# Written-out layers, norms joined with the stages behind them, and a re-staged third block

### What is the reference?

```python
# block 1, two layers: attention over 1024 tokens, 2 heads of 64, then a gated feed-forward part
xl = ln(x) * g1 + b1n
q, k, v = rotary(xl @ wq + bq), rotary(xl @ wk + bk), xl @ wv + bv
x = x + softmax(q @ k.T / 8) @ v @ wo
h = (ln(x) * g2 + b2n) @ w1 + b1
x = x + (h * sigmoid(1.702 * h)) @ w2
# block 2, two layers: window attention, 8 heads of 64, windows of 64 tokens that look one window back
h = shift_token(x)                       # upper half of the features from the token before
q, k, v = split(h @ wqkv); q, k = xpos(l2norm(q) * qs), xpos(l2norm(k) * ks)
x = x + local_softmax(8 * q @ k.T, mask) @ v @ wo
a, g = split((ln(shift_token(x)) * lg + lb) @ w1 + b1)
x = x + (a * gelu(g)) @ w2 + b2
# block 3: 16 heads of 8 over 128 tokens back, mixed by a gate with attention over pooled latents
local = local_attention(split(x @ qkv_w + qkv_b)); remote = latent_attention(x) @ rout_w + rout_b
gate = sigmoid(local @ gl_w + remote @ gr_w)
x = (gate * local + (1 - gate) * remote) @ out_w + out_b
# block 4: 64 experts of width 32; scores are sorted per expert, summed in groups of 64, the best 512 groups kept
```

### Which lines change?

The two hardware loops over layers become Python loops, so each layer's instructions are written out. `layer_norm` takes a `Stage`: the stage behind the norm then runs in the norm's block, its lists appended to those of each engine, and the scalings of chunks 2 and 3 are placed among that stage's first units. This is done for A1, A4, F4 and G1; the load of weights for a next layer, the shift and GpSimd's tables are left out where no layer follows. F3 goes into the block of F2. In the last layer's F4, GpSimd fills the value and maximum tiles of block 3 (fills that stood in G1); G1's masking of the queries moves from GpSimd to VectorE and ScalarE. G4 takes each chunk through in turn. In block 4 the group sums are spread by 16 transposes into PSUM in place of a transfer through DRAM, and the ranking compares from there.

```diff
-        def layer_norm(tag, src, dst, gain=None, bias=None, loads=None, shift=False, add=None, shifted=None):
+        def layer_norm(tag, src, dst, gain=None, bias=None, loads=None, shift=False, add=None, shifted=None, then=None):
...
                         average(3)
-                        for c in range(1, NCH):
-                            distribute(c)
+                        distribute(1)
+                        if then is not None:
+                            then.multiply(pe, scaled if gain is None else normed, distribute)
+                        else:
+                            distribute(2)
+                            distribute(3)
...
+                        scale(1)
+                        if then is not None:
+                            then.combine(dve, scale)
+                        else:
+                            scale(2)
+                            scale(3)
...
-            with nc.Fori(0, LAYERS) as l:
-                layer_norm("n1", H, XL, g1[:, 0:1], b1n[:, 0:1])
-
+            for l in range(LAYERS):
...
+                        layer_norm("n1", H, XL, g1[:, 0:1], b1n[:, 0:1],
+                                   then=Stage(g, fetch, side, multiply, activate, combine))
...
+                        def project(c):
+                            pe.wait_ge(exped, NG - 1 + c // 2)
+                            pe.wait_ge(normed, 4 * c + 4)
+                            for j, w in enumerate(weights):
+                                last = pe.matmul(bank[c], w, Q[:, j, cs(c)], start=(j == 0), stop=(j == len(weights) - 1), skip_group_check=True)
+                            last.then_inc(summed, 1)
+
                         scores(0)
                         scores(1)
                         for n in range(NG + 1):
                             if n + 2 < NG:
                                 scores(n + 2)
+                            if n >= NG - 1:
+                                project(n - NG + 1)
                             if n >= 2:
                                 mix(n - 2)
                             if n:
                                 turn(n - 1)
+                        project(2)
                         mix(NG - 1)
+                        project(3)
...
+                    def clean(pool):
+                        for c in range(NCH):
+                            pool.memset(VM[:, 4 * c:4 * c + 4, :], 0.0).then_inc(tabled, 1)
+                        pool.wait_ge(tabled, NCH)
+                        for h in range(4):
+                            e = (h + 2) % 4
+                            pool.memset(VM[:, :, h * P:(h + 1) * P].rearrange("p n (q d) -> p n q d", q=4)[:, :, :, e * GH:(e + 1) * GH], 1.0)
+                        pool.memset(MT[:, :, SEQ:SEQ + P], 0.0)
...
+                    layer_norm("n4", H, XL, lg[:, 0:1], lb[:, 0:1], shift=True,
+                               then=Stage(g, fetch, side if more else clean, multiply, activate, combine))
...
+                def fetch(sp):
+                    for d, s in parts:
+                        sp.dma_start(d, s).then_inc(loaded, 16)
+                    sp.wait_ge(loaded, LOADED)
+
+                def multiply(pe, ready, distribute):
+                    pe.wait_ge(loaded, LOADED)
+                    for c in range(NCH):
...
+                            if c == 0:
+                                distribute(2 + i)
...
+                def combine(dve, scale):
+                    scale(2)
+                    scale(3)
+                    dve.memset(KM[:, :, :, 0:P], 0.0)
+                    dve.memset(QM[:, :, T:T + P], 0.0)
+                    dve.wait_ge(loaded, LOADED)
...
+                layer_norm("n5", X, XL, add=H, then=Stage(g, fetch, None, multiply, activate, combine))
...
                     for c in range(NCH):
-                        dve.wait_ge(rem_rdy, c + 1)
-                        dve.tensor_scalar(R[:, cs(c)], bank[c], brout[:, 0:1], None, ALU.add).then_inc(rem, 1)
-                    dve.wait_ge(rem, NCH)
-                    for c in range(NCH):
-                        dve.tensor_tensor(D[:, cs(c)], LT[:, cs(c)], R[:, cs(c)], ALU.subtract).then_inc(diff, 1)
...
+                        dve.wait_ge(rem, c + 1)
+                        dve.scalar_tensor_tensor(out=D[:, cs(c)], in0=LT[:, cs(c)], scalar=brout[:, 0:1], in1=bank[c],
+                                                 op0=ALU.subtract, op1=ALU.subtract).then_inc(diff, 1)
...
-                    pe.wait_ge(summed, 1)
-                    pe.transpose(psb[0:NT, 0, 0:P], G[:], ident[:]).then_inc(turned_g, 1)
+                    pe.wait_ge(gated, NU - 3)
+                    pe.wait_ge(summed, 2)
+                    for n in range(NT):
+                        last = pe.transpose(Gb[:, n * P:(n + 1) * P], Gc[:, n:n + 1].broadcast_to([P, P]), ident[:])
+                    last.then_inc(spread, 1)
                     unit(NU - 1)
```

More of the change, by code:

```diff
@@ L1 @@
+from collections import namedtuple
 from contextlib import ExitStack
@@ L144, in _ @@
                             sp.wait_ge(loaded, loads(sp, loaded))
+                    if then is not None:
+                        @block.sync
+                        def _(sp):
+                            then.fetch(sp)
+                        if then.side is not None:
+                            @block.gpsimd
+                            def _(pool):
+                                then.side(pool)
                     @block.tensor
@@ L208, in _, with finish @@
                         root(1)
-                        if gain is not None:
+                        def finish(c):
+                            act.wait_ge(scaled, c + 1)
+                            act.activation(dst[:, cs(c)], dst[:, cs(c)], ACT.Identity, bias=bias).then_inc(normed, 1)
+                        if then is not None:
+                            then.activate(act, finish)
+                        elif gain is not None:
                             for c in range(NCH):
-                                act.wait_ge(scaled, c + 1)
-                                act.activation(dst[:, cs(c)], dst[:, cs(c)], ACT.Identity, bias=bias).then_inc(normed, 1)
+                                finish(c)
                         if shifted is not None:
@@ L253, in _ @@
                         invert(1)
-                        for c in range(1, NCH):
-                            scale(c)
-                clear(g)
+                        scale(1)
+                        if then is not None:
+                            then.combine(dve, scale)
+                        else:
+                            scale(2)
+                            scale(3)
+                clear(g + then.flags if then is not None else g)
         def project_add(tag, weights, sources, dst):
@@ L970, in _, with side @@
                                         rest(n - 1)
+                                    if c == 0:
+                                        scale(2 + h)
                             rest(2 * NCH - 1)
-                        @block.gpsimd
-                        def _(pool):
+                        def side(pool):
                             for n in range(2 * NCH):
@@ L996, in build, with fetch, side, multiply @@
                     project_add("A3", [wo[:]], [att], H)
-                layer_norm("n2", H, XL, g2[:, 0:1], b2n[:, 0:1])
-                g = loaded, hid_rdy, scaled, sig_rdy, hid_out, sum_rdy, added, tabled = sems("A4", "loaded hid_rdy scaled sig_rdy hid_out sum_rdy added tabled", st)
-                with ExitStack() as sa, nc.Block() as block:
+                g = loaded, hid_rdy, sloped, sig_rdy, hid_out, sum_rdy, added, tabled = sems("A4", "loaded hid_rdy sloped sig_rdy hid_out sum_rdy added tabled", st)
+                with ExitStack() as sa:
                     sg = sb("A_sg", [P, 2, CH], stack=sa)
                     hb = sb("A_hb", [P, 2, CH], stack=sa)
[L1006 to L1011, removed]
+                    def fetch(sp):
+                        if l + 1 < LAYERS:
+                            sp.wait_ge(loaded, issue(sp, loaded, attention_weights(l + 1)))
+                    def side(pool):
                         rope_tables(pool, tabled)
-                    @block.tensor
-                    def _(pe):
+                    def multiply(pe, ready, distribute):
                         def down(u):
@@ L1028, in _, with activate @@
                         down(4 * NCH - 1)
-                    @block.scalar
-                    def _(act):
-                        act.wait_ge(scaled, 1)
+                    def activate(act, finish):
+                        act.activation(warm[:], eps[:, 0:1], ACT.Sigmoid)
+                        finish(0)
+                        act.wait_ge(sloped, 1)
                         for u in range(4 * NCH):
@@ L1038, in _, with combine @@
                                            scale=1.702).then_inc(sig_rdy, 1)
-                    @block.vector
```

(127 more changed lines are left out.)

208 lines of the change are left out of this document (73 added, 135 removed).

### What does the profiler show before the change?

One profiled execution on the slowest core, in us unless ns is written; L12 is line 12 of the kernel. 1 busy time (PEld: TensorE's weight loads), 2 busy tenths in 40 slices (PEclk: granted clock), 3 DMA queues, 4 the chain that ended last, 5 costly groups with the idle time before them and its releaser, 6 DMA issues. The chain is left out here.

```text
span 1369.4 us, 29347 instructions
## 1 busy us (share of the span) xinstructions
PE 1148.6 (84%) x11417; PEld 692.9 (51%) x11417; DVE 899.3 (66%) x1527; ACT 592.5 (43%) x1385; POOL 448.1 (33%) x397
## 2 busy tenths in 40 slices
PE   7899887899798869897868899656996799983997
PEld 5577645577544448553437754423663254432443
DVE  3777543777446858433876624498466579998787
ACT  2566342666335659343658723300662255430100
POOL 0366310566206965212994402433442000000000
PEclk9999997999999989999998999889997799995999
DMA  2200000200002200011210001000000011100001
GB/s 60 73 16 1 2 12 17 72 2 1 4 9 54 61 20 3 2 64 32 60 44 3 3 31 44 13 3 4 4 5 14 0 29 20 20 14 26 12 27 46
DMA packets 56395, 31.73 MB, mean 23 GB/s; under 512 B 37986, under 2 KB 49484, under 8 KB 55628
## 3 DMA queue, kind: packets, MB, share of 16 engines
q1 hardware_dynamic: 56268, 29.95, 8.6%
HBM read 20.74 MB, written 1.06 MB: 16 GB/s over the span
## 5 line engine op out<-in xcount | busy, mean ns | idle before, releaser
L310 POOL TENSOR_TENSOR A_pr<-A_pr,A_rs 128x1024 f32<-128x1024 f32 x64 | 121.1, 1893 | 65.5 <-DVE A_rs L374 65.4
L364 DVE TENSOR_REDUCE A_mx<-psb 128x1 f32<-128x1024 f32 x64 | 77.8, 1215 | 20.9 <-PE psb L323 20.9
L1106 POOL TENSOR_TENSOR F_raw<-F_raw,F_rc 128x1024 f32<-128x1024 f32 x32 | 75.6, 2362 | 21.5 <-DVE F_raw L1171 21.0
L407 ACT ACTIVATE A_pr<-psb,A_nm 128x1024 f32<-128x1024 f32 x64 | 71.4, 1115 | 22.4 <-DVE A_nm L368 22.2
L334 PE MATMUL psb<-ident,A_pr 128*128 128x128 f32 x512 | 70.2, 280 | 3.2 <-POOL A_pr L310 3.1
L1125 PE MATMUL psb<-F_wqkv,F_hst 128*128 128x512 f32 x128 | 62.5, 611 | 9.3 <-ACT F_hst L1183 4.5
L1760 PE MATMUL psb<-XL,M_wg 128*128 128x512 f32 x128 | 66.0, 597 | 3.7 <-DVE M_hall L1861 3.6
L2007 PE MATMUL psb<-M_hb,M_wd 128*128 128x512 f32 x128 | 68.2, 615 | 0.0
L334 PEld LDWEIGHTS psb<-ident,A_pr 128*128 128x128 f32 x512 | 55.0, 141 | 25.9 <-POOL A_pr L310 15.8
L1811 ACT ACTIVATE M_hall<-psb,M_bu 128x512 f32<-128x512 f32 x64 | 44.0, 687 | 55.8 <-PE psb L1757 55.7
L1136 PE MATMUL psb<-ident,F_raw 128*128 128x128 f32 x256 | 37.0, 290 | 35.4 <-POOL F_raw L1109 35.4
(11 more groups left out here) (343 smaller groups left out, 2969.9 us busy)
## 6 DMA issues: line engine op xcount, KB each, us to landing
F_VS<-F_V SPq DMA_DIRECT2D x62, 128.0 KB, 2.3
F_raw<-in_c_xpos_dram SPq DMA_DIRECT2D x4, 1024.0 KB, 4.9
F_wqkv<-in_L_ffn_wqkv_dram SPq DMA_DIRECT2D x4, 768.0 KB, 6.5
A_w<-in_L_attn_w_dram SPq DMA_DIRECT2D x4, 256.0 KB, 2.9
F_wo<-in_L_ffn_wo_dram SPq DMA_DIRECT2D x4, 256.0 KB, 7.0
M_wu<-in_L_ffn_Wup_dram SPq DMA_DIRECT2D x16, 64.0 KB, 2.1
M_wg<-in_L_ffn_Wgate_dram SPq DMA_DIRECT2D x16, 64.0 KB, 2.2
M_wd<-in_L_ffn_Wdown_dram SPq DMA_DIRECT2D x16, 64.0 KB, 1.8
```

Source lines behind the costliest of these rows:

```text
L310: pool.tensor_tensor(p, p, rs[:, u % 2:u % 2 + 1].broadcast_to([P, SEQ]), ALU.mult).then_inc(scaled, 1)
L364: dve.tensor_reduce(mx[:, u % 2:u % 2 + 1], sview(u), AX, ALU.max).then_inc(maxed, 1)
L407: act.activation(pr[:, u % NP, :], sview(u), ACT.Exp, bias=nm[:, u % 2:u % 2 + 1], scale=scale, accum_out=su[:, u % 2:u % 2 + 1]).then_inc ...
L1106: pool.tensor_tensor(rs[:, o, :], rs[:, o, :], rc[:, o, :], ALU.add).then_inc(unit, 1)
```

### How long did it take before?

| | |
|---|---|
| time, median of 3 runs (lowest to highest) | 1368.47 us (1363.56 to 1369.98) |
| profiled execution: time, span | 1371.17 us, 1369.4 us |
| granted TensorE clock, mean share of full speed | 0.936 |
| TensorE matmul busy | 1148.6 us (84%) |
| VectorE busy | 899.3 us (66%) |
| ScalarE busy | 592.5 us (43%) |
| GpSimd busy | 448.1 us (33%) |
| instruction loads (queue 8) | 91 packets, 1.49 MB |

### What happened to the run time?

New time over old: 0.9717, so faster.

The new kernel takes 1331.65 us (median of 4 runs, 1329.07 to 1333.07), the kernel before 1369.22 us beside it: ratio 0.9717, 95% interval 0.9674 to 0.9760, so 37.6 us by the medians and 38.1 by the two profiled spans. One of the four executions of the kernel before (1392.04 us) and two of a later run lay more than 1.5% above the fastest of their kernel; the ratios leave them out, the medians do not. The forecast was 1322 us, between 1300 and 1344.

What follows compares the result with a forecast made beforehand. The prediction took fill and drain at the barriers between stages, not one engine, as the bound. Its terms, 5 + 5 + 6 + 13 + 5 + 8 + 4 = 46 us off 1368.5, gave 1322 us, between 1300 and 1344.

Steps and rivals of the forecast that it cites:

- The jump back: Second layer of block 2: GpSimd restarts with 12.20 us idle against 6.74; writing out removes the difference, 5 us.
- The join of the second feed-forward stage: Block 2, both layers: scaling the norm's last chunks beside the stage's first products fills VectorE's gaps, 6 us.
- The join of the first feed-forward stage: Block 1, both layers: VectorE idles 3.03 us before the gated stage; overlapping norm and stage gains 5 us.
- The output projection inside the window attention: Block 2: products put into the draining attention; half of the residual adds' 28.5 us of waits counted as gained, 13 us.
- The third block's first stage: Block 3: GpSimd's fills move a stage earlier, so VectorE's first multiplies speed up; the load wait stays; 8 us.
- The join of the projections: Block 1, norm before the projections: chunk 0 goes ahead while later chunks are scaled; about 2.5 us a layer, 5 in all.
- the last stage of the third block: End of block 3: drops 4 of 20 VectorE passes and overlaps the rest, 4 us.
- The ranking: Block 4: swaps a transfer for 16 transposes, counted as no gain.
- The feared slowdown by doubled code: Some ten repeated stages each wait about 6 us on instructions, giving back 60 us, near 1383 us; chance of slower 0.04.

### Why the total came out in the range though its terms were off

The main cause, outright: written-out layers are the largest single part of the 37.6 us, some 15 to 17 of them at the two places where the loops jumped back, about 10 in block 1 alone, where TensorE idled 4.60 us at the jump and then ran at a granted clock of 0.50. With both loops put back into the new kernel the ratio to the old one was 0.9860 (0.9818 to 0.9901) in place of 0.9717, 19.6 us; the two stretches with the jumps grew by some 16 us, and where the rest comes from is only in part shown. The other half is spread over the joins and the re-staged third block. That the total lies in the range is partly luck: terms that were off in opposite directions cancelled.

- **The jump back was counted as 5 us, from GpSimd's idle time in block 2 alone.** This is the step that failed most. Block 2 gave 5.4 us. Block 1 was not looked at: there TensorE idled 4.60 us behind the jump, and the granted clock of the next 16 us was 0.50, so that groups of eight products that take 0.95 us at full speed took 1.71. With block 1 alone as a loop again the new kernel took 1343.15 us, 11.5 more. In the kernel before, the two queues that load instructions carried three packets between 208 and 214 us, around that idle time; with the layers written out and nothing else changed they carried none between 207 and 211 us, and TensorE idled 1.04 us. The Trainium skill, "Runtime: NRT & Kernel Launch", section "Instruction fetch mechanics", says that a taken branch to a target outside the pages at hand has to wait until that page is fetched; the trace agrees, with these packets and with 4.60 us of idle time for which no wait is shown. That the packets held TensorE's own instructions is not shown.
- **That the slow products follow from the idle time is shown without a loop.** A wait that held TensorE idle for 5.46 us at the same place, 4.4 more than without it, made the stretch 12.8 us longer, at a granted clock of 0.50. One of the four executions of that kernel, with 1332.86 us, shows next to no loss, so the fall is not certain.
- **The join of the second feed-forward stage was counted as 6 us and gained nothing.** With that stage in a block of its own again the kernel took 1329.65 us, ratio 0.9711 against 0.9717. Joined, TensorE waits 1.49 us for ScalarE, which first loads its table for 1.28 us and then adds the first bias for 0.71; apart, it waits 1.79 us at the barrier, so the wait itself loses nothing. But in the new kernel the granted clock then fell to 0.51, and the first two pairs of products take 2.08 and 1.64 us, not 1.10 and 1.02. The last two scalings wait behind them, and from the norm's first pass to the first gated product it is 16.4 us, not 15.7. Where the clock stayed at 1.00, in the profile of the new kernel with block 1 as a loop, the same joined stage took 14.8 us; so at full speed the join gains some 0.9 us a layer, where 3 were counted. The Trainium skill, "ScalarE: Activation LUTs", section "What ACT_TABLE_LOAD costs", puts the load at about 1283 ns; the trace agrees, with 1.28 us.
- **The join of the first feed-forward stage was counted as 5 us and gained 2.5** by the traces: 28.7 to 26.2 us in two layers. VectorE's idle time was read as gain, but 4.39 us of waiting now stand ahead of the third scaling, because TensorE's first products ran at a granted clock of 0.51. With that clock at 1.00, in the profile of the new kernel with block 1 as a loop, that wait was 2.73 us and the first layer's stretch 11.5 us instead of 13.2 (before 14.4). So the 2.9 us a layer that this join can give are close to what was counted, and the granted clock, which the prediction left out, took back about half.
- **The output projection inside the window attention was counted as 13 us and gained 5.7.** The prediction took half of the adds' waiting as gain. Those waits were TensorE at work: before, the four projections took 13.97 us in a row, and after, they are still four of 3.6 us each on the same engine, between its other products; only gaps and one barrier were saved.
- **The third block's first stage was counted as 8 us and gained 5.7.** The fills did leave, and four multiplies take 1.67 us from the start, so that from VectorE's first work on the keys to the first maxima it is 15.0 us, before 23.9. But TensorE waits 13.52 us for the loads, and the scalings of chunks 2 and 3, now behind the first products, come after that wait: VectorE's work on the keys begins 27.8 us behind the norm's first pass, before 24.6.
- **The join of the projections (2.2 us in the first layer, counted as 2.5) and the last stage of the third block (3.8, counted as 4) came out close to what was counted.** In the second layer the join cannot be told from the jump. The ranking, counted as nothing, gained 1.2.
- **The feared slowdown by doubled code did not come**: the instruction queue carried 87 packets, before 91.

The sum of 46 us and the measured 37.6 lie close because the jump was counted some 11 us too small and three joins (both feed-forward stages and the output projection) together some 17 too large.

What stays open: the kernel before with its layers written out alone took 1359.90 and, timed again, 1359.56 us, ratios 0.9933 and 0.9891. That is 9 and 15 us, where its profiles show 16.7 and 14.7 us saved at the jumps. Other stages gave some of it back, where the granted clock was lower: its mean in the second of these profiles was 0.929, before 0.936, and between the last norm and the stage behind it 1.9 us went to a stretch at 0.52 that ran at 1.00 before. Why the clock falls at one place in one kernel and not in another stays open. The separate shares of the other stages are differences between traces, and no run took them apart.

### What carries over to other kernels?

Look at a loop's jump on every engine, TensorE first: here 4 to 5 us without work at one place cost about 10 us, because the norm behind it ran at half the clock. Before counting a join as gain, ask what the first product of the next stage then waits for, here a table load and a bias, or loads that end later, and at what clock it then runs: here that took back half of one join's gain and turned another into a loss. Waiting on an engine that is itself busy is not idle time that an overlap can win.

### What did the runs show of the hardware?

From the first pass of the first norm to the first projection it took 24.5, 25.8 and 32.0 us in the three profiles in which the second norm is a block of its own, and 20.7 to 28.6 us in the five in which it is joined with the projections. Timeline of TensorE there, in the first profile of written-out layers alone:

```profile
16.09 1.71 PE L165 MATMUL psb<-mean,n_sq 128*128 128x1 f32 x8
...
27.90 4.31 PE L174 MATMUL psb<-ident,n_rstd 128*128 128x128 f32 x24
```

and in the kernel before:

```profile
16.13 1.28 PE L162 MATMUL psb<-mean,n_sq 128*128 128x1 f32 x8
...
22.56 3.14 PE L171 MATMUL psb<-ident,n_rstd 128*128 128x128 f32 x24
```

Groups of eight products that take 0.95 us at full speed took 1.71 until about 30 us in the one; in the other they were already fast from about 17 us on, in identical code. A window before 30 us reads a granted clock of 1.00 in both, but that says nothing: the trace's records of the clock begin at 30.8 us in the one and at 16.8 us in the other, just where the products become fast. Two more profiles, of the new kernel with block 1 as a loop and with the wait, have the same slow start, with 28.6 and 28.2 us. A difference of 6 us between two profiles of this kernel can be just that, which is why single stretches are compared above.

The same idle time did not always have the same sequel: behind 1.49 us of waiting for the first bias the products ran at a granted clock of 0.51 in the new kernel and at 1.00 in the one with block 1 as a loop.
